# Batch 1's tokens and gate logits from one product per tile, and the tile sums of the ranks on VectorE

## The chip, the cores and the metric

The kernel runs on one core of one Trainium2 chip. Times are device microseconds of that core (us); the profile describes one execution of the program. Engines are TensorE (PE; its weight loads are listed as PEld), VectorE (DVE), ScalarE (ACT), GpSimd (POOL) and SyncE (SP, which issues most of the DMAs).

## The reference

The input x is 2 batches of 128 channels by 32x32 places, so 1024 tokens of 128 channels for each batch. What is computed, cut to what matters:

```python
x = x + conv_attention(_ln_c(x), W, b)     # two softmax normalisations of a 1024x1024 matrix per batch
t = tokens(x)                              # (2, 1024, 128)
n = layernorm(t)                           # per token
gate_logits = n @ Wg + bg                  # 8 experts
top_w, top_i = top_k(gate_logits, 2); top_w = softmax(top_w)
for e in range(8):
    h = gelu(n @ W1[e] + b1[e])            # 128 -> 512
    out = out + w_dense[:, e:e+1] * (h @ W2[e] + b2[e])
t = t + out
```

Only the two chosen experts of a token have a weight other than zero, so the kernel computes those two alone.

## The kernel before, in words

**Stages.** x stays in SBUF as channels by tokens, 8 tiles of 128 tokens for each batch. Attention of batch 0 runs first (0 to 67 us), then attention of batch 1 (to 112 us), with the routing of batch 0's tokens put between its steps. Then comes the expert stage: 46 expert tiles of 128 rows, 23 for each batch (`TB` = 23, `G` = 46), each one with a single expert. Tiles 0 to 22 are batch 0's. While they are computed, batch 1's tokens are routed; tiles 23 to 45 are batch 1's. Last come the weighting of the results, a transpose back and the output.

**Routing a batch** has these links, each waiting for the one before. `route_tokens` on PE (L512) transposes the 8 tiles of x to tokens by channels, into the two PSUM banks of `ps_a`. DVE takes statistics of each token (`route_stats`, L943; `route_moments`), then a reciprocal square root in some ten small operations (`route_seed`, `route_rstd`, L972). `route_gate` on PE (L523) multiplies the same 8 tiles of x by the centred gate weights `gate_wc`, 8 columns each, into `gate_bank` in `ps_o`; DVE copies the logits out (`route_gate`, L985) and scales them, finds the best two and marks them in `chosen` (`route_pick`, L989). `route_rank` on PE (L531) counts, with ones and with a triangle of ones, how many tokens before each token chose the same expert: one product inside the tile, and eight products that add up the earlier tiles. `route_slots` on DVE (L1018) turns these ranks into row numbers in DRAM, `slot_of`. ACT writes the normalised tokens (`route_norm`, L741), POOL scatters them to DRAM with 16 indirect DMAs (`scatter_x`, L395), and SP loads them back, a tile at a time (L308).

**The order of work is written out by hand**, for every engine, as one loop over p = 0 to 47 of the expert stage. In step p, PE runs `hidden(p)` (four products, L631), `tokens(p + 2)` (a transpose, L549) and `outputs(p - 1)` (four products, L640). Each of these products appears as two instructions. After `hidden(0)` and `tokens(2)` comes `route_tokens(1)` (p = 0), after `outputs(0)` comes `route_gate(1)` (p = 1), after `outputs(3)` comes `route_rank(1)` (p = 4). DVE runs in step p: `add_bias(p - 2)` (L1138, frees the output bank that `outputs(p)` will write), `first_weights(p + 2)` (L1063, copies the expert's first weights to where `hidden(p + 2)` reads them), and in `within` (L1156) the routing of batch 1:

```python
if (p, place) == (0, 1): route_stats(b, 0)
elif (p, place) == (1, 1): route_stats(b, 1); route_moments(b); route_seed(b); route_rstd(); route_gate(b)
elif (p, place) == (2, 0): route_pick(b, 0); route_pick(b, 1)
elif (p, place) == (2, 1): add_bias(1); route_pick(b, 2); route_pick(b, 3)
elif (p, place) == (5, 0): route_slots(b)
```

The waits that tie them: `hidden(g)` waits for `first_weights(g)` and for ACT's copy of the tokens; `outputs(g)` waits for ACT's `gelu(g)` and for `add_bias(g - 2)`. Most routing operations on DVE go through `chained` (L935), which waits until the operation before has finished. ACT runs `gelu(p)`, `copy_tokens(p + 2)` and, for p = 2 to 5, two `route_norm` each. POOL scatters the results of the first four tiles, then batch 1's tokens, then the other results.

Of the kernel before, what the change touches and what calls it, by code (L numbers as in the profile page):

```python
# [9 lines left out]
ALU = mybir.AluOpType  # L10
ACT = mybir.ActivationFunctionType
# [7 lines left out]
def metaformer_block(  # L19
# [36 lines left out]
    with ExitStack() as ctx:  # L56
        def sb(name, shape, dt=F32):
            return ctx.enter_context(nc.sbuf_tensor(name, shape, dt))
# [11 lines left out]
        qk_bias_s = sb("qk_bias_s", [P, 2])  # L70
        v_bias = sb("v_bias", [P, C])
        gate_w_sb = sb("gate_w_sb", [P, E])
        gate_wc = sb("gate_wc", [P, E])
        gate_b_sb = sb("gate_b_sb", [P, E])
        ident = sb("ident", [P, P])
        ones = sb("ones", [P, P])
        mean_w = sb("mean_w", [P, P])
        before = sb("before", [P, P])
# [44 lines left out]
        map_f = sb("map_f", [1, TB])  # L123
        tile_map = sb("tile_map", [1, G], I32)
        slot_of = sb("slot_of", [P, B, TOP, NT], I32)

        w1_sb = sb("w1_sb", [P, E, H + HT])
        w1_now = sb("w1_now", [P, RING, H + HT])
# [2 lines left out]
        b2_sb = sb("b2_sb", [P, E, C])  # L131


        rstd0, rvar0 = (seeds[:, k * N:(k + 1) * N].rearrange("p (h n) -> p h n", n=HALF) for k in range(2))
        xf_rows = seeds[:, :].rearrange("p (k t c) -> p k t c", k=TOP, c=C + 1)
        xs_sb = qk_hi.bitcast(F32)[:, :, :, :].rearrange("p b w n -> p (b w n)")[:, 0:ROWS * (C + 1)].rearrange("p (r c) -> p r c", c=C + 1)
# [60 lines left out]
        def tile(i):  # L197
            return slice(i * P, (i + 1) * P)
# [17 lines left out]
        MIX_FIRST = 37  # L216
        MAP_READY = TB - LOOK
        STEPS = G + 2
        N_CONSTS = 1 + NT + TB + 2 * E + (E - 1) + 2


        LOG, SLOT, SEL1, SEL2, TMP, TMP2 = range(6)
# [2 lines left out]
        def mix_bank(b, q):  # L225

            return (ps_a if b == 0 or q < 2 else ps_h)[:, q % 2, 0:N // QUARTERS]
# [6 lines left out]
        def y_of(b, k, i):  # L234

            return y_tok[b][:, k, i * QUARTERS // NT, i % (NT // QUARTERS), :]

        def token_bank(g):

            return ps_h[:, g, 0:P] if g < 2 else ps_x  # L240
# [18 lines left out]

        gate_bank = ps_o[:, 0, 0:NT * E]  # L260


        rank_bank = ps_a[:, 1, 0:(NT + 1) * E]

        def experts_of(engine, tiles, expert):

# [61 lines left out]
        def _(pool):  # L328
            pool.memset(mean_w[:, :], 1.0 / C).then_inc(norm_consts, 1)
            pool.memset(eps_col[:, :], EPS_C).then_inc(norm_consts, 1)  # L330
            pool.memset(ident[:, :], 0.0).then_inc(zeroed, 1)
            pool.memset(ones[:, :], 1.0).then_inc(before_set, 1)
            pool.memset(before[:, :], 0.0).then_inc(zeroed, 1)
            pool.memset(e_upto[:, :, :], 0.0).then_inc(zeroed, 1)
# [10 lines left out]
                pool.memset(tile_nos[:, i:i + 1], float(i)).then_inc(consts_set, 1)  # L345
            for e in range(E):
                pool.memset(e_nos[:, e:e + 1], float(e)).then_inc(consts_set, 1)
            pool.wait_ge(zeroed, 4)
            pool.affine_select(out=ident[:, :], in_=ident[:, :], compare_op=ALU.not_equal, fill=1.0, base=0,
                               pattern=[[-1, P]], channel_multiplier=1).then_inc(consts_set, 1)  # L350

            pool.affine_select(out=before[:, :], in_=before[:, :], compare_op=ALU.is_ge, fill=1.0, base=0,
# [69 lines left out]
        def _(pe):  # L422
# [56 lines left out]
            def col_logits(b, i):  # L479

                if i >= 2:
                    pe.wait_ge(negz_done, b * NT + i - 1)
                for k in range(NT):
                    if i < 2:
                        pe.wait_ge(row_min_done, b * NT + (NT if i == 1 else max(k + 1, NT - 1)))
                    mm = pe.transpose(ps_s[:, i % 2, k // (NT // 2), tile(k % (NT // 2))], s_rows[:, k, tile(i)], ident[:, :])  # L486
                mm.then_inc(col_mm, 1)

            def spread_lse(b, part):
                pe.wait_ge(row_lse_done, 2 * b + part + 1)  # L490
                for i in LSE_PARTS[part]:
                    j = b * NT + i
                    mm = pe.transpose(ps_o[:, i // (NT // 2), tile(i % (NT // 2))],
                                      row_lse[:, j:j + 1].to_broadcast([P, P]), ident[:, :])
                mm.then_inc(lse_mm, 1)

            def plan_v(b, i):
# [8 lines left out]
                mm.then_inc(pv_mm, 1)  # L506


            def by_token(i):
                return ps_a[:, i // (NT // 2), tile(i % (NT // 2))]  # L510

            def route_tokens(b):  # L512
                pe.wait_ge(t_done, 2 * (b + 1))
                if b == 0:
                    pe.wait_ge(qk_full, 2 * N_X)
                    pe.wait_ge(v_done, N_X)
                else:
                    pe.wait_ge(slots_done, b)
                for i in range(NT):
                    mm = pe.transpose(by_token(i), x_sb[:, b, tile(i)], ident[:, :])  # L520
                mm.then_inc(t_tr, 1)

            def route_gate(b):  # L523
# [7 lines left out]
            def route_rank(b):  # L531

                pe.wait_ge(sel_done, b + 1)
                pe.wait_ge(xf_done, 2 * b + 1)
                pe.matmul(rank_bank[:, E:], ones_r[:, :], chosen[:, :], start=True, stop=False)
                pe.matmul(rank_bank[:, 0:E], before_r[:, :], chosen[:, 0:E], start=False, stop=False)
                pe.matmul(rank_bank[:, E:NT * E], before_r[:, :], chosen[:, E:], start=False, stop=False)
                for t in range(2, NT + 1):
                    mm = pe.matmul(rank_bank[:, t * E:], ones_r[:, :], chosen[:, 0:(NT + 1 - t) * E], start=False, stop=(t == NT))
                mm.then_inc(rank_mm, 1)  # L540


            def tokens(g):
                pe.wait_ge(xs_in[g % ROWS], g // ROWS * 16 + 16)
                if g < 2:
                    pe.wait_ge(negz_done, B * NT - 1)
                else:
                    pe.wait_ge(xt_done, g)
                pe.transpose(token_bank(g), xs_sb[:, g % ROWS, 0:C], ident[:, :]).then_inc(xs_tr, 1)  # L549

            def keep_warm(products, out):

# [58 lines left out]
            def mix(b, q):  # L611

                pe.wait_ge(combined, mixed(b, q))
                if b == 0 and q >= 2:
                    pe.wait_ge(out_done, mixed(0, q - 2))
                if b == 1 and q < 2:
                    pe.wait_ge(out_done, mixed(0, q + 2))
                for i in quarter_tiles(q):
                    mm = pe.transpose(mix_bank(b, q)[:, tile(i % (NT // QUARTERS))], y_of(b, 1, i), ident[:, :])
                mm.then_inc(mix_mm, 1)  # L620

            def hidden(g):
# [27 lines left out]
            for p in range(STEPS):  # L650
                if p < G:
                    hidden(p)
                if p == 0:
                    pe.wait_ge(t_done, 2 * B - 1)
                if p + 2 < G:
                    tokens(p + 2)
                if 1 <= p <= G:
                    outputs(p - 1)
                if p == 4:
                    route_rank(B - 1)  # L660
                if p == 0:
                    route_tokens(B - 1)
                if p == 1:
                    route_gate(B - 1)
                if p == MAP_READY:
                    pe.wait_ge(map_done, B)
                if p in MIXES:
                    mix(0, MIXES.index(p))
                experts_of(mybir.EngineType.PE, range(p + LOOK, min(p + LOOK + 1, G)), expert)
# [4 lines left out]
        def _(act):  # L674
# [66 lines left out]
            def route_norm(b, i):  # L741

                if i == NT // 2:
                    if b == 0:
                        act.wait_ge(norm_done, N_X)
                    else:
                        act.wait_ge(scattered[0], 16 * TOP * NT)
                    act.wait_ge(rstd_done, b + 1)
                rstd, shift = rsq[:, 1, :], rsq[:, 3, :]
                ins = act.activation(xf_rows[:, 0, i, 0:C], ps_a[:, i // (NT // 2), tile(i % (NT // 2))], ACT.Identity,  # L750
                                     bias=shift[:, i:i + 1], scale=rstd[:, i:i + 1])
                if i in (NT // 2 - 1, NT - 1):
                    ins.then_inc(xf_done, 1)
# [84 lines left out]
        def _(dve):  # L838
# [98 lines left out]
                steps[0] += 1  # L937
                op(*args).then_inc(route_step, 1)

            def by_token(i):  # L940
                return ps_a[:, i // (NT // 2), tile(i % (NT // 2))]

            def route_stats(b, half):  # L943

                if half == 0:
                    dve.wait_ge(t_tr, b + 1)
                for i in range(half * NT // 2, (half + 1) * NT // 2):
                    ins = dve.bn_stats(stats[:, i, :], by_token(i))
                steps[0] += 1
                ins.then_inc(route_step, 1)  # L950

# [31 lines left out]
                return a.unsqueeze(2).to_broadcast([P, NT, E])  # L983

            def route_gate(b):  # L985
                dve.wait_ge(gate_mm, b + 1)
                dve.tensor_copy(gl[:, LOG].rearrange("p t e -> p (t e)"), gate_bank).then_inc(gate_copied, 1)

            def route_pick(b, part):  # L989

# [27 lines left out]
            def route_slots(b):  # L1018
                tiles, ends, base = (tiles_e[:, k, :] for k in range(3))
                in_expert, total = rank_bank[:, 0:NT * E].rearrange("p (t e) -> p t e", e=E), rank_bank[:, NT * E:]  # L1020
                dve.wait_ge(rank_mm, b + 1)
                chained(dve.tensor_tensor, cmp[:, :, :], total.unsqueeze(2).to_broadcast([P, E, NT]),
                        tile_starts[:, :].unsqueeze(1).to_broadcast([P, E, NT]), ALU.is_gt)
                chained(dve.tensor_reduce, tiles, cmp[:, :, :], AX.X, ALU.add)
# [226 lines left out]
```

## Time and profile before

| what | value |
|---|---|
| time, median of 3 runs (lowest, highest) | 222.28 us (221.52, 224.15) |
| the profiled execution: time, span | 221.81 us, 220.0 us |
| PE, PEld busy | 195.0 us (89%), 157.4 us (72%) |
| DVE busy | 128.5 us (58%) |
| ACT busy | 132.8 us (60%) |
| POOL busy | 85.2 us (39%) |
| granted TensorE clock, mean | 0.97 of full speed |

The span is what the profile covers, from the first to the last instruction; 1.8 us of the execution's time lie around it. Times such as "112.80" are us from the start of the span. Busy time is the union of the times in which an engine had an instruction running; two instructions of one engine can overlap, so the distance from one start to the next start, not the length of one, says how fast a run of them goes.

### The profile page before, as it was taken

What the parts mean: (1) busy time and instruction counts of PE and PEld (TensorE: products, weight loads), DVE (VectorE), ACT (ScalarE), POOL (GpSimd) and SP (SyncE); (2) the same over time, 40 slices, a digit from 0 to 9 for tenths busy, and PEclk for the clock granted to TensorE, in tenths of its full rate; (3) what the DMA queues carried; (4) which work ended last, traced back from release to release, by engine and by line L of the source; (5) the groups of instructions that cost most, each with busy time, mean ns of one, the idle gap of its engine ahead of it and who ended that gap; (6) DMA issues with size and microseconds to landing.
All of it is one profiled execution on the core that took longest, in us unless ns stands there. A gap on an engine that the chain in (4) does not pass through costs nothing.

```text
span 220.0 us, 4447 instructions
## 1 busy us (share of the span) xinstructions
PE 195.0 (89%) x1274; PEld 157.4 (72%) x1274; DVE 128.5 (58%) x403; ACT 132.8 (60%) x361; POOL 85.2 (39%) x167
## 2 busy tenths in 40 slices
PE   3897999799999994699999999999999999999222
PEld 0374886465548764566479999999999999999111
DVE  0275897788749897877468873333333334664224
ACT  2358497876462568544645876667766666676222
POOL 8300000000000506776000477777777777554300
PEclk9999999999999999999999999999999999999755
DMA  4999997000000001111461111114443461121262
GB/s 136 283 185 148 263 333 307 4 1 0 0 3 0 0 0 41 48 48 60 100 142 37 30 60 48 53 58 124 122 111 102 125 207 52 43 77 39 85 191 95
DMA packets 24744, 20.69 MB, mean 94 GB/s; under 512 B 3889, under 2 KB 20529, under 8 KB 24721
## 3 DMA queue, kind: packets, MB, share of 16 engines
q1 hardware_dynamic: 21648, 15.21, 28.1%
q0 software_dynamic: 2496, 5.13, 7.3%
q8 instruction: 11, 0.18, 0.4%
q10 hardware_dynamic: 576, 0.08, 0.2%
q14 instruction: 13, 0.10, 0.2%
HBM read 11.19 MB, written 9.21 MB: 93 GB/s over the span
## 4 chain that ended last, share of the span: by engine, by line
PE 73%; DVE 10%; issue 6%; DMA 5%; ACT 3%; SPq 1%; POOL 0%; POOLq 0%; DVEq 0%; ACTq 0%
PE ps_s L631 19%; PE ps_s L640 18%; PE ps_o L504 12%; PE ps_s L462 5%; PE ps_s L486 5%; DMA conv_wt_sb<-conv_wt 2%; PE ps_o L549 2%; DMA lse_bc<-ys_scratch 2%; PE ps_a L432 2%; DVE s_rows L890 2%; PE ps_o L462 2%; PE ps_a L444 2%; PE ps_o L554 1%; ACT qk_hi L704 1%; ACT qk L708 1%
## 5 line engine op out<-in xcount | busy, mean ns | idle before, releaser
L806 ACT ACTIVATE plan<-ps_s,w_now 128x128 f32<-128x128 f32 x184 | 52.6, 369 | 30.5 <-PE ps_s L631 30.4
L408 POOL DMA_INDIRECT ys_scratch<-s_rows,qk_hi x46 | 44.5, 968 | 38.7 <-DVE s_rows L1138 28.3
L631 PE MATMUL ps_s<-xt_sb,w_now 128*128 128x128 f32 x368 | 49.2, 277 | 0.0
L640 PE MATMUL ps_s<-w_sb,plan 128*128 x368 | 48.9, 276 | 0.2 <-ACT plan L806 0.2
L631 PEld LDWEIGHTS ps_s<-xt_sb,w_now 128*128 128x128 f32 x368 | 44.8, 192 | 0.6 <-DVE w_now L1063 0.2
L640 PEld LDWEIGHTS ps_s<-w_sb,plan 128*128 128x128 f32 x368 | 44.7, 192 | 0.6 <-issue 0.4
L1138 DVE TENSOR_TENSOR s_rows<-ps_s,b_sb 128x128 f32<-128x128 f32 x46 | 13.4, 291 | 44.2 <-PE ps_s L640 43.8
L402 POOL DMA_INDIRECT xs_scratch<-seeds,slot_of x32 | 30.9, 967 | 17.0 <-issue 9.5
L504 PE MATMUL ps_o<-plan,vs_sb 128*128 128x512 f32 x64 | 30.6, 600 | 2.2 <-ACT plan L738 1.8
L715 ACT ACTIVATE plan<-s_rows,row_min 128x1024 f32<-128x1024 f32 x16 | 18.4, 1152 | 14.7 <-DVE s_rows L890 14.0
L738 ACT ACTIVATE plan<-negz,col_min 128x1024 f32<-128x1024 f32 x16 | 18.3, 1146 | 12.5 <-PE ps_o L504 8.2
L486 PEld LDWEIGHTS ps_s<-ident,s_rows 128*128 128x128 f32 x128 | 14.6, 141 | 11.2 <-issue 5.3
L913 DVE CUSTOM_DVE_ANT_0 negz<-ps_s,lse_bc 128x1024 f32<-128x1024 f32 x16 | 19.4, 1222 | 5.5 <-PE ps_s L486 5.1
L1063 DVE COPY w_now<-w_sb 128x516 f32 x46 | 20.2, 440 | 1.1 <-issue 1.1
L486 PE MATMUL ps_s<-ident,s_rows 128*128 128x128 f32 x128 | 16.6, 274 | 4.2 <-DVE s_rows L890 3.2
L504 PEld LDWEIGHTS ps_o<-plan,vs_sb 128*128 128x128 f32 x64 | 10.9, 190 | 12.2 <-issue 9.8
L390 POOL IOTA seeds<- 128x8 int32 x2 | 0.2, 148 | 44.9 <-DVE xn L857 44.9
L890 DVE TENSOR_SCALAR_CACHE_REDUCE s_rows<-ps_s 128x1024 f32<-128x1024 f32 x12 | 14.6, 1224 | 1.5 <-PE ps_s L462 0.6
L799 ACT ACTIVATE xt_sb<-ps_o 128x128 f32<-128x128 f32 x44 | 13.0, 295 | 0.0
L549 PE MATMUL ps_o<-ident,qk_hi 128*128 128x128 f32 x44 | 12.1, 274 | 0.0
L428 PE MATMUL ps_a<-x_sb,mean_w 128*128 128x512 f32 x8 | 6.2, 863 | 3.5 <-DMA x_sb<-x 3.5
L279 DVE TENSOR_TENSOR qk_lo<-qk,qk_hi 128x512 fp32r<-128x512 f32 x8 | 5.5, 691 | 6.1 <-ACT qk L708 6.1
(152 smaller groups left out, 243.5 us busy)
## 6 DMA issues: line engine op xcount, KB each, us to landing
w_sb<-w SPq DMA_DIRECT2D x2, 2048.0 KB, 17.0
qk_hi<-xs_scratch SPq DMA_DIRECT2D x46, 64.5 KB, 2.0
xs_scratch<-negz SPq DMA_DIRECT2D x2, 774.0 KB, 12.5
xs_scratch<-lse_bc SPq DMA_DIRECT2D x2, 709.5 KB, 14.5
x_sb<-x SPq DMA_DIRECT2D x4, 256.0 KB, 4.8
negz<-ys_scratch SPq DMA_DIRECT2D x4, 256.0 KB, 4.0
lse_bc<-ys_scratch SPq DMA_DIRECT2D x4, 256.0 KB, 4.1
ys_scratch<-s_rows,qk_hi POOLq DMA_INDIRECT x46, 2.3
```

The costliest lines, as they stand in the source:

```text
L402: pool.indirect_dma_start((xs0_dram, xs1_dram)[b], bass.IndirectOffsetOnAxis(slot_of[:, b, k, i:i + 1], 0), xf_rows[:, k, i, :], None).the ...
L408: pool.indirect_dma_start((ys0_dram, ys1_dram)[g // TB], bass.IndirectOffsetOnAxis(xs_sb[:, g % ROWS, C:C + 1].bitcast(I32), 0), ys_sb[:, ...
L486: mm = pe.transpose(ps_s[:, i % 2, k // (NT // 2), tile(k % (NT // 2))], s_rows[:, k, tile(i)], ident[:, :])
L504: mm = pe.matmul(ps_o[:, h, :], vs_sb[:, j % 2, :], plan[:, j % 2, cols(h)], start=(i == 0), stop=(i == NT - 1))
L631: mm = pe.matmul(ps_h[:, g % 2, tile(k)], w1_now[:, g % RING, tile(k)], xt_sb[:, g % 2, :], start=True, stop=True)
L640: mm = pe.matmul(ps_y[:, g % 2, :], act_g[:, g % 4, tile(k)], w2_sb[:, bass.ds(expert[g], 1), k, :].rearrange("p o c -> p (o c)"), start=( ...
L715: act.activation(plan[:, j % 2, :], s_rows[:, j % NT, :], ACT.Exp, bias=row_min[:, j:j + 1], scale=-1.0, accum_out=row_sum[:, j:j + 1])\
L738: act.activation(plan[:, j % 2, :], negz[:, j % 2, :], ACT.Exp, bias=col_min[:, j:j + 1], scale=-1.0, accum_out=col_sum[:, j:j + 1]).then_ ...
L806: ins = act.activation(act_g[:, g % 4, tile(k)], ps_h[:, g % 2, tile(k)], ACT.Gelu, bias=w1_now[:, g % RING, H + k:H + k + 1])
L890: dve.tensor_scalar(s_rows[:, j % NT, :], row_buf(j % NT).rearrange("p h n -> p (h n)"), 0.0, BIG, ALU.add, ALU.min, accum_out=row_min[:, ...
L913: dve.tensor_tensor_reduce(out=negz[:, j % 2, :], in0=ps_s[:, j % 2].rearrange("p h n -> p (h n)"), in1=lse_bc[:, j // NT, :], scale=1.0, ...
L1063: dve.tensor_copy(w1_now[:, g % RING, :], w1_sb[:, bass.ds(expert[g], 1), :].rearrange("p o h -> p (o h)"))\
```

## The change

- `ident` (128 columns) and `gate_wc` (8 columns) become two parts of one tile `ident_gate`. For batch 1, `route_tokens` is no longer a transpose but a matmul of each tile of x with all 136 columns. It leaves the transposed tile and its 8 gate logits side by side in PSUM, three tiles in a bank: tiles 0 to 2 and 5 to 7 in `ps_a`, tiles 3 and 4 in `ps_o`.
- PE's `route_gate(1)` is gone. DVE's `route_gate(1)` copies the logits from three banks with three copies.
- `route_rank(1)` has two products in place of ten: the sums of each tile and the ranks inside each tile.
- DVE's `route_slots(1)` gets five chained operations ahead of the others: a copy of the sums, three additions of shifted copies (by 1, 2 and 4 tiles), and the addition of the ranks inside the tile. They work on `ahead`, whose leading part POOL sets to zero at the start.
- ACT's `route_norm` waits, for batch 1, for the copy of the logits too. Batch 0 is computed as before.

```diff
-        ident = sb("ident", [P, P])
+        ident_gate = sb("ident_gate", [P, P + E])
...
+        ahead = sb("ahead", [P, 2, NT // 2 + NT, E])
...
+        ident, gate_wc = ident_gate[:, 0:P], ident_gate[:, P:P + E]
...
+        TOKEN_BANKS = [(ps_a[:, 0], range(0, 3)), (ps_o[:, 0], range(3, 5)), (ps_a[:, 1], range(5, NT))]
+        def with_gate(tiles_bank):
+            bank, tiles = tiles_bank
+            return bank[:, 0:len(tiles) * (P + E)].rearrange("p (t c) -> p t c", c=P + E)
...
+        rank1_bank = ps_a[:, 1, 0:2 * NT * E]
...
+            pool.memset(ahead[:, :, 0:NT // 2, :], 0.0).then_inc(consts_set, 1)
...
             def route_tokens(b):
...
-                    mm = pe.transpose(by_token(i), x_sb[:, b, tile(i)], ident[:, :])
+                    if b == 0:
+                        mm = pe.transpose(by_token(b, i), x_sb[:, b, tile(i)], ident)
+                    else:
+                        bank = next(k for k in TOKEN_BANKS if i in k[1])
+                        mm = pe.matmul(with_gate(bank)[:, i - bank[1].start, :], x_sb[:, b, tile(i)], ident_gate[:, :],
+                                       start=True, stop=True)
                 mm.then_inc(t_tr, 1)
...
             def route_rank(b):
                 pe.wait_ge(sel_done, b + 1)
                 pe.wait_ge(xf_done, 2 * b + 1)
+                if b == 1:
+                    pe.matmul(rank1_bank[:, NT * E:], ones_r[:, :], chosen[:, :], start=True, stop=True)
+                    pe.matmul(rank1_bank[:, 0:NT * E], before_r[:, :], chosen[:, :], start=True, stop=True).then_inc(rank_mm, 1)
+                    return
...
-                if p == 1:
-                    route_gate(B - 1)
...
                         act.wait_ge(scattered[0], 16 * TOP * NT)
+                        act.wait_ge(gate_copied, B)
...
             def route_gate(b):
...
+                    for bank in TOKEN_BANKS:
+                        ins = dve.tensor_copy(gl[:, LOG, bank[1].start:bank[1].stop, :], with_gate(bank)[:, :, P:])
+                    ins.then_inc(gate_copied, 1)
...
                 dve.wait_ge(rank_mm, b + 1)
+                if b == 1:
+                    low = NT // 2
+                    here, there = ahead[:, 0], ahead[:, 1]
+                    chained(dve.tensor_copy, here[:, low:, :], rank1_bank[:, NT * E:].rearrange("p (t e) -> p t e", e=E))
+                    for by in (1, 2, 4):
+                        chained(dve.tensor_tensor, there[:, low:, :], here[:, low:, :], here[:, low - by:low - by + NT, :], ALU.add)
+                        here, there = there, here
+                    total = here[:, low + NT - 1, :]
+                    chained(dve.tensor_tensor, there[:, low:, :], rank1_bank[:, 0:NT * E].rearrange("p (t e) -> p t e", e=E),
+                            here[:, low - 1:low - 1 + NT, :], ALU.add)
+                    in_expert = there[:, low:, :]
```

## Rows read from the trace of the kernel before

**Rows 1.** Page, chain of waits that ended last: shares of the span by line.

```profile
PE ps_s L631 19%; PE ps_s L640 18%; PE ps_o L504 12%; PE ps_s L462 5%; PE ps_s L486 5%; DMA conv_wt_sb<-conv_wt 2%; PE ps_o L549 2%; DMA lse_bc<-ys_scratch 2%; PE ps_a L432 2%; DVE s_rows L890 2%; PE ps_o L462 2%; PE ps_a L444 2%; PE ps_o L554 1%; ACT qk_hi L704 1%; ACT qk L708 1%
```

**Rows 2.** Windows: stretch, length, busy us (instructions) by engine, clock, DMA.

```profile
140.00:160.00 20.00, 20.00 (x181) 20.00 (x180) 7.23 (x22) 13.39 (x53) 15.25 (x16) 1.00 0.34 95
```

**Rows 3.** Timeline of PE, 112 to 129: start, length, line, tiles, count.

```profile
112.80 1.09 PE L520 MATMUL ps_a<-ident,x_sb 128*128 128x128 f32 x8 [0.27 <-DVE x_sb L1131]
...
115.62 1.85 PE L528 MATMUL ps_o<-gate_wc,x_sb 128*128 128x8 f32 x16
117.33 1.14 PE L631 MATMUL ps_s<-xt_sb,w_now 128*128 128x128 f32 x8
...
120.31 1.06 PE L640 MATMUL ps_s<-w_sb,plan 128*128 x8
121.30 1.16 PE L631 MATMUL ps_s<-xt_sb,w_now 128*128 128x128 f32 x8
...
124.34 1.14 PE L631 MATMUL ps_s<-xt_sb,w_now 128*128 128x128 f32 x8
...
128.23 1.13 PE L631 MATMUL ps_s<-xt_sb,w_now 128*128 128x128 f32 x8
```

**Rows 4.** Timeline of DVE, 113 to 131, the same columns.

```profile
113.93 0.89 DVE L948 BATCH_NORM_STATS2 stats<-ps_a 128x6 f32<-128x128 f32 x4 [0.85 <-PE ps_a L520]
...
119.16 0.22 DVE L987 COPY gl<-ps_o 128x64 f32<-128x64 f32 x1
119.55 0.29 DVE L1138 TENSOR_TENSOR s_rows<-ps_s,b_sb 128x128 f32<-128x128 f32 x1 [0.18 <-PE ps_s L640]
...
120.27 0.64 DVE L999 MAX8 top<-gl 128x8 f32<-128x8 f32 x8
120.83 0.42 DVE L1063 COPY w_now<-w_sb 128x516 f32 x1
...
123.45 0.43 DVE L1063 COPY w_now<-w_sb 128x516 f32 x1 [0.24 <-issue]
...
125.06 0.22 DVE L938 TENSOR_TENSOR cmp<-ps_a,tile_starts 128x64 f32<-128x64 f32 x1
125.31 0.22 DVE L938 TENSOR_REDUCE tiles_e<-cmp 128x8 f32<-128x64 f32 x1
...
126.67 0.28 DVE L1032 TENSOR_REDUCE slot_of<-gl 128x16 int32<-128x128 f32 x1
126.87 0.60 DVE L1063 COPY w_now<-w_sb 128x516 f32 x1
...
130.06 0.29 DVE L1138 TENSOR_TENSOR s_rows<-ps_s,b_sb 128x128 f32<-128x128 f32 x1 [0.30 <-issue]
```

**Rows 5.** Timeline of ACT, 119 to 122, the same columns.

```profile
119.68 0.84 ACT L750 ACTIVATE seeds<-ps_a,rsq 128x128 f32<-128x128 f32 x2
120.40 1.15 ACT L806 ACTIVATE plan<-ps_s,w_now 128x128 f32<-128x128 f32 x4
```

**Rows 6.** Timelines of POOL, SP, PE: batch 1's scatter, loads, tile 23; page, DMA issues.

```profile
127.55 0.96 POOL L402 DMA_INDIRECT xs_scratch<-seeds,slot_of  x1 [0.30 <-issue]
...
148.85 20.73 SPq L308 DMA_DIRECT2D qk_hi<-xs_scratch  x21
...
155.94 0.27 PE L549 MATMUL ps_o<-ident,qk_hi 128*128 128x128 f32 x1
...
qk_hi<-xs_scratch SPq DMA_DIRECT2D x46, 64.5 KB, 2.0
```

**Rows 7.** The page's granted clock in 40 slices; timeline of PE at three places.

```profile
PEclk9999999999999999999999999999999999999755
...
85.16 0.98 PE L486 MATMUL ps_s<-ident,s_rows 128*128 128x128 f32 x7 [3.01 <-DVE s_rows L890]
...
199.33 0.38 PE L619 MATMUL ps_a<-ident,negz 128*128 128x128 f32 x2
...
213.09 0.69 PE L619 MATMUL ps_a<-ident,lse_bc 128*128 128x128 f32 x2 [8.22 <-DVE lse_bc L1205]
```

More of the change, by code:

```diff
@@ L72, in metaformer_block @@
         gate_w_sb = sb("gate_w_sb", [P, E])
-        gate_wc = sb("gate_wc", [P, E])
         gate_b_sb = sb("gate_b_sb", [P, E])
-        ident = sb("ident", [P, P])
+        ident_gate = sb("ident_gate", [P, P + E])
         ones = sb("ones", [P, P])
@@ L218, in metaformer_block @@
         STEPS = G + 2
-        N_CONSTS = 1 + NT + TB + 2 * E + (E - 1) + 2
+        N_CONSTS = 2 + NT + TB + 2 * E + (E - 1) + 2
         LOG, SLOT, SEL1, SEL2, TMP, TMP2 = range(6)
@@ L260, in metaformer_block, with by_token @@
         gate_bank = ps_o[:, 0, 0:NT * E]
+        TOKEN_BANKS = [(ps_a[:, 0], range(0, 3)), (ps_o[:, 0], range(3, 5)), (ps_a[:, 1], range(5, NT))]
+        def with_gate(tiles_bank):
+            bank, tiles = tiles_bank
+            return bank[:, 0:len(tiles) * (P + E)].rearrange("p (t c) -> p t c", c=P + E)
+        def by_token(b, i):
+            if b == 0:
+                return ps_a[:, i // (NT // 2), tile(i % (NT // 2))]
+            bank = next(n for n, (_, tiles) in enumerate(TOKEN_BANKS) if i in tiles)
+            return with_gate(TOKEN_BANKS[bank])[:, i - TOKEN_BANKS[bank][1].start, 0:P]
         rank_bank = ps_a[:, 1, 0:(NT + 1) * E]
+        rank1_bank = ps_a[:, 1, 0:2 * NT * E]
         def experts_of(engine, tiles, expert):
@@ L330, in _ @@
             pool.memset(eps_col[:, :], EPS_C).then_inc(norm_consts, 1)
-            pool.memset(ident[:, :], 0.0).then_inc(zeroed, 1)
+            pool.memset(ident, 0.0).then_inc(zeroed, 1)
             pool.memset(ones[:, :], 1.0).then_inc(before_set, 1)
@@ L347, in _ @@
                 pool.memset(e_nos[:, e:e + 1], float(e)).then_inc(consts_set, 1)
+            pool.memset(ahead[:, :, 0:NT // 2, :], 0.0).then_inc(consts_set, 1)
             pool.wait_ge(zeroed, 4)
-            pool.affine_select(out=ident[:, :], in_=ident[:, :], compare_op=ALU.not_equal, fill=1.0, base=0,
+            pool.affine_select(out=ident, in_=ident, compare_op=ALU.not_equal, fill=1.0, base=0,
                                pattern=[[-1, P]], channel_multiplier=1).then_inc(consts_set, 1)
@@ L485, in col_logits @@
                         pe.wait_ge(row_min_done, b * NT + (NT if i == 1 else max(k + 1, NT - 1)))
-                    mm = pe.transpose(ps_s[:, i % 2, k // (NT // 2), tile(k % (NT // 2))], s_rows[:, k, tile(i)], ident[:, :])
+                    mm = pe.transpose(ps_s[:, i % 2, k // (NT // 2), tile(k % (NT // 2))], s_rows[:, k, tile(i)], ident)
                 mm.then_inc(col_mm, 1)
@@ L493, in spread_lse @@
                     mm = pe.transpose(ps_o[:, i // (NT // 2), tile(i % (NT // 2))],
-                                      row_lse[:, j:j + 1].to_broadcast([P, P]), ident[:, :])
+                                      row_lse[:, j:j + 1].to_broadcast([P, P]), ident)
                 mm.then_inc(lse_mm, 1)
@@ L506, in plan_v @@
                 mm.then_inc(pv_mm, 1)
-            def by_token(i):
-                return ps_a[:, i // (NT // 2), tile(i % (NT // 2))]
             def route_tokens(b):
@@ L519, in route_tokens @@
                 for i in range(NT):
-                    mm = pe.transpose(by_token(i), x_sb[:, b, tile(i)], ident[:, :])
+                    if b == 0:
+                        mm = pe.transpose(by_token(b, i), x_sb[:, b, tile(i)], ident)
[3 more added lines that the diff above has]
+                                       start=True, stop=True)
                 mm.then_inc(t_tr, 1)
@@ L548, in tokens @@
                     pe.wait_ge(xt_done, g)
-                pe.transpose(token_bank(g), xs_sb[:, g % ROWS, 0:C], ident[:, :]).then_inc(xs_tr, 1)
+                pe.transpose(token_bank(g), xs_sb[:, g % ROWS, 0:C], ident).then_inc(xs_tr, 1)
             def keep_warm(products, out):
@@ L618, in mix @@
                 for i in quarter_tiles(q):
-                    mm = pe.transpose(mix_bank(b, q)[:, tile(i % (NT // QUARTERS))], y_of(b, 1, i), ident[:, :])
+                    mm = pe.transpose(mix_bank(b, q)[:, tile(i % (NT // QUARTERS))], y_of(b, 1, i), ident)
                 mm.then_inc(mix_mm, 1)
@@ L747, in route_norm @@
                         act.wait_ge(scattered[0], 16 * TOP * NT)
+                        act.wait_ge(gate_copied, B)
                     act.wait_ge(rstd_done, b + 1)
                 rstd, shift = rsq[:, 1, :], rsq[:, 3, :]
-                ins = act.activation(xf_rows[:, 0, i, 0:C], ps_a[:, i // (NT // 2), tile(i % (NT // 2))], ACT.Identity,
+                ins = act.activation(xf_rows[:, 0, i, 0:C], by_token(b, i), ACT.Identity,
                                      bias=shift[:, i:i + 1], scale=rstd[:, i:i + 1])
@@ L938, in chained @@
                 op(*args).then_inc(route_step, 1)
-            def by_token(i):
-                return ps_a[:, i // (NT // 2), tile(i % (NT // 2))]
             def route_stats(b, half):
@@ L947, in route_stats @@
                 for i in range(half * NT // 2, (half + 1) * NT // 2):
-                    ins = dve.bn_stats(stats[:, i, :], by_token(i))
+                    ins = dve.bn_stats(stats[:, i, :], by_token(b, i))
                 steps[0] += 1
@@ L985, in route_gate @@
             def route_gate(b):
-                dve.wait_ge(gate_mm, b + 1)
-                dve.tensor_copy(gl[:, LOG].rearrange("p t e -> p (t e)"), gate_bank).then_inc(gate_copied, 1)
+                if b == 0:
+                    dve.wait_ge(gate_mm, b + 1)
+                    dve.tensor_copy(gl[:, LOG].rearrange("p t e -> p (t e)"), gate_bank).then_inc(gate_copied, 1)
+                else:
+                    for bank in TOKEN_BANKS:
+                        ins = dve.tensor_copy(gl[:, LOG, bank[1].start:bank[1].stop, :], with_gate(bank)[:, :, P:])
+                    ins.then_inc(gate_copied, 1)
             def route_pick(b, part):
```

## The prediction

> **What bounds the kernel now.** I read the page's chain of waits first [rows 1]: the two products of the expert stage on PE (L631, L640) are its largest lines, 19% and 18% of the span. The windows view then shows that stage in the steady state: from 140 to 160 PE is busy 20.00 of 20.00 us, DVE 7.23 [rows 2]. A step has 17 PE instructions (8, 1 and 8); from `hidden(5)` at 124.34 to `hidden(7)` at 128.23 are two steps of 1.94 us, 0.114 an instruction [rows 3]. What PE loses before this stretch is never won back; what it gains there moves the end.
>
> The change sits earlier, between 112 and 130, so I laid the timelines of PE and DVE beside each other [rows 3, 4]. There the picture is another one. Four pairs of rows are to be seen:
>
> - PE's `outputs(2)` starts at 120.31; the `add_bias(0)` that it needs ran from 119.55 to 119.84. Slack 0.47.
> - PE's `hidden(4)` starts at 121.30; its `first_weights(4)` ran from 120.83 to 121.25. PE starts 0.05 us after DVE: no slack.
> - `hidden(5)` starts at 124.34; `first_weights(5)` ended at 123.45 + 0.43 = 123.88. Slack 0.46.
> - `hidden(7)` starts at 128.23; `first_weights(7)` ended at 126.87 + 0.60 = 127.47. Slack 0.76.
>
> DVE starts at 113.93, released by the last transposed tile, and from there to 130.06 its longest stops in these rows are 0.18, 0.24 and 0.30 us, at the register loads between steps. So in this stretch PE and DVE run neck and neck, and DVE is a chain that begins when `route_tokens` ends. The gate products, which PE does until 117.33, end 1.8 us before DVE copies them at 119.16: they are not on DVE's chain.
>
> **The change part by part.**
>
> *Token products.* The 8 transposes are one instruction each, and DVE's statistics wait for the last of them: eight take 1.09 us, one alone 0.27 [rows 3, 6], so they are (1.09 - 0.27) / 7 = 0.117 apart. A matmul of this type is two instructions, as L528 shows with 16 for 8 products [rows 3]. The price of 136 columns isn't in the trace. From below it is the 8-column gate product, (117.33 - 115.62) / 16 = 0.107 per instruction; from above the transposes' 0.117 times 136/128 = 0.124. The expert stage's 128-column instructions go at 0.114; I take that, as the nearest in width and kind. 16 x 0.114 = 1.82 in place of 8 x 0.117 = 0.94: DVE's chain starts **0.9 us later** (0.8 to 1.0).
>
> *Gate products* gone: PE gets back 1.71 us [rows 3], after the token products have taken 0.9. `hidden(2)` starts near 116.5 in place of 117.33. That brings nothing while `outputs(2)` and `hidden(4)` wait for DVE.
>
> *Gate copies.* Three for one, not chained. The eight independent MAX8 take 0.64 us [rows 4], so each one more costs some 0.07 to 0.08, a little more with 24 elements. Two more: **0.13 us** (0 if the 0.18 us stop behind the copy hides them, 0.5 if each costs the 0.25 of a chained one, below).
>
> The Trainium skill bears on this term, with a rule that speaks against the change: "VectorE: DVE Perf Modes", section "The DRAIN you can't avoid", says that the flush after each operation is paid with a semaphore or without, and "Rules for kernel authors" there asks for fewer operations. By it the two copies would cost 0.5. The MAX8 row, 0.08 apart, speaks against that for independent operations of this size.
>
> *Five operations in `route_slots`.* Each is 64 elements and chained; two such started 0.25 apart, 125.06 and 125.31 [rows 4]. 5 x 0.25 = **1.25 us** ahead of `slot_of` and `first_weights(7)`. Ends: 5 x 0.22 = 1.1 without the gap between them, 5 x 0.32 = 1.6 if each took the 0.28 of the 128-element one that writes `slot_of`, and the gap.
>
> *Rank products*: eight of ten are gone from PE, at the 0.107 of the other narrow products: 0.86 us back [rows 3]. They lie behind `outputs(3)`, and `hidden(5)` then waits for `first_weights(5)`.
>
> *The rest.* POOL's memset of `ahead` lies among its constants at the start, and PE waits for those only behind batch 0's eight row products (L578): nothing. Without that cover it would cost one small operation, which I bound by the 0.22 of a 64-element one on DVE. ACT's extra wait ends with the copies, at about 120.5; behind it on ACT stand two `route_norm` (0.84), then `gelu(3)` (1.15) [rows 5], which ends near 122.4; `outputs(3)` needs it at 123.4: nothing either, with 1.0 us of cover.
>
> **The sum, at each place where PE meets DVE.** DVE's slip is 0.9 + 0.13 = 1.03 up to `route_slots`, and 1.03 + 1.25 = 2.28 behind it.
>
> - `hidden(4)`: PE was released by DVE and has no slack: 121.25 + 1.03 + 0.05 = 122.33, or +1.03.
> - Then 17 instructions at 0.114 and two rank products at 0.107: 124.48. `first_weights(5)` ends at 123.88 + 1.03 = 124.91: `hidden(5)` at 124.96, +0.62.
> - `hidden(7)`: PE would be there at 128.23 + 0.62 = 128.85; `first_weights(7)` ends at 127.47 + 2.28 = 129.75: 129.80, or +1.57.
> - `outputs(7)` is the last close one: `add_bias(5)` ends at 130.35 + 2.28 = 132.63, PE gets there at about 131.2 + 1.57 = 132.8. From here DVE is ahead, and PE carries its delay through the back-to-back steps to the end.
>
> The 0.60 of `first_weights(7)` is longer than its usual 0.43, so 0.17 of it may go when its neighbours move; I take **+1.5 us**. With the ends of the terms it is +0.9 to +2.3. POOL's first scatter of batch 1 starts 1.8 to 2.4 us later than 127.55; its rows are loaded from 148.85 and the first tile is transposed at 155.94, while such a load takes 2.0 us [rows 6]. That leaves 5 us, and POOL slips at most 0.9 us more than PE: no new wait.
>
> Against the profiled execution, 221.81 + 1.5 = 223.3; against the median of the three runs, which is 0.47 higher, 223.8. I say **223.5 us**, between the two.
>
> **The rivals.**
>
> 1. *PE stays the bound.* If DVE's slip were hidden, PE would keep what it saves: 1.71 + 0.86 - 0.88 = 1.7, so 220.1 us. For it: PE is the longest part of the chain of waits, and it has 16 instructions less. Against it: the 0.05 us between `first_weights(4)` and `hidden(4)`. It needs DVE's slip under 0.1 us there, where the token products alone make 0.9. Chance 0.11.
> 2. *The granted clock falls, and it is clearly slower.* PE now gets pauses: 1.3 us ahead of `outputs(2)`, then 0.5, 0.5 and 0.9. If the clock fell to the lower level of 1.2 GHz for two steps, each pair of transposes shows what that costs: 0.69 for 0.38 [rows 7], a factor of 1.8, so 1.5 us per step: 3.0 more, 226.3 us. It decides if one of these pauses is enough. Against it: a pause of 3.01 us at 82 to 85 lies in slices at full clock; only the last three slices fall below [rows 7]. Chance 0.06.
> 3. *Each independent operation on DVE costs a whole chained slot.* Then the copies cost 0.5 and the slip is 0.4 larger at each meeting: +1.9, 223.9 us. Against it the MAX8 row. Chance 0.10. (The rule of the Trainium skill's "VectorE: DVE Perf Modes" named above would make it so.)
>
> **How the numbers follow.** The forecast has 0.73. Its own range, from the lowest run plus 0.9 to the median plus 2.3, is 222.4 to 224.6; rival 3 lies inside. That is 0.83 before any drift between sessions, so I widen it by 0.5 at either end, about the distance between the profiled execution and the median: 221.9 to 225.0. About 1% (2.2 us) is what can be told from no change here. Slower by more: rival 2, and the upper end of the forecast and of rival 3, 0.15. Faster by more: a part of rival 1, whose 1.7 us lie within 1%, 0.04. The same: 0.81.
>
> **What would show it.** After: DVE's statistics at about 114.8; `hidden(4)` near 122.3 and `hidden(7)` near 129.8, both right behind a `first_weights` copy; PE idle 1 us ahead of `outputs(2)` and again ahead of `hidden(7)`; then steps of 1.9 us as before, and the end 1.5 us later. It is wrong if `hidden(7)` starts before 128.2, if the token products take under 1.2 us, if the five operations are under 1 us together, or if PE waits for rows of batch 1 near 157.

## The result and the profile after

The changed kernel takes 223.46 us (median of 11 runs), the kernel before 221.75 us (median of 11 runs). The ratio is 1.0095, with a 95% interval of 1.0053 to 1.0136: slower by 1.2 to 3.0 us, which is by about as much as was forecast (223.5 us, +1.5). The ratio leaves out runs in a slower state (225.76, 339.41 and 507.99 us of the changed kernel's 11), and so isn't the quotient of the two medians, 1.0077.

Chain of waits that ended last, shares of the span by engine, from the page of the kernel before (first row) and of the changed one (second row): TensorE's share went from 73% to 67%, VectorE's from 10% to 14%.

```profile
PE 73%; DVE 10%; issue 6%; DMA 5%; ACT 3%; SPq 1%; POOL 0%; POOLq 0%; DVEq 0%; ACTq 0%
...
PE 67%; DVE 14%; issue 7%; DMA 5%; ACT 4%; SPq 1%; POOL 0%; DVEq 0%; POOLq 0%; ACTq 0%
```

In the profiled execution of the changed kernel batch 1's token products start 1.20 us later than in the one of before, in a part that the change doesn't touch (the reason comes with e6 and e7). So positions are compared from that start on: 112.80 before [rows 3], 114.00 after. PE's timeline after (start, length, line, tiles, count, idle time before and its releaser):

```profile
114.00 0.96 PE L538 MATMUL ps_a<-ident_gate,x_sb 128*128 128x136 f32 x6 [0.27 <-DVE x_sb L1166]
114.80 0.63 PE L538 MATMUL ps_o<-ident_gate,x_sb 128*128 128x136 f32 x4
115.26 0.86 PE L538 MATMUL ps_a<-ident_gate,x_sb 128*128 128x136 f32 x6
115.96 1.05 PE L654 MATMUL ps_s<-xt_sb,w_now 128*128 128x128 f32 x8
...
122.34 1.15 PE L663 MATMUL ps_s<-w_sb,plan 128*128 x8 [1.43 <-DVE s_rows L1173]
123.54 1.16 PE L654 MATMUL ps_s<-xt_sb,w_now 128*128 128x128 f32 x8
...
126.17 1.16 PE L654 MATMUL ps_s<-xt_sb,w_now 128*128 128x128 f32 x8 [0.32 <-DVE w_now L1098]
...
130.87 1.16 PE L654 MATMUL ps_s<-xt_sb,w_now 128*128 128x128 f32 x8 [0.64 <-DVE w_now L1098]
...
133.76 0.27 PE L572 MATMUL ps_o<-ident_gate,qk_hi 128*128 128x128 f32 x1
134.10 1.15 PE L663 MATMUL ps_s<-w_sb,plan 128*128 x8
135.09 1.08 PE L654 MATMUL ps_s<-xt_sb,w_now 128*128 128x128 f32 x8
```

PE, which had no such pause in [rows 3], now stops three times for VectorE with a releaser named: ahead of `outputs(2)` (122.34), `hidden(5)` (126.17) and `hidden(7)` (130.87). `hidden(4)` at 123.54 and `outputs(7)` at 134.10 are short stops of the same kind, of about 0.2 us against PE's usual steps, with no releaser in their rows. VectorE's timeline after, the same columns:

```profile
116.16 0.70 DVE L967 BATCH_NORM_STATS2 stats<-ps_a 128x6 f32<-128x128 f32 x3 [1.87 <-PE ps_a L538]
...
121.40 0.18 DVE L1010 COPY gl<-ps_a 128x24 f32<-128x24 f32 x1
121.49 0.17 DVE L1010 COPY gl<-ps_o 128x16 f32<-128x16 f32 x1
121.57 0.17 DVE L1010 COPY gl<-ps_a 128x24 f32<-128x24 f32 x1
121.80 0.29 DVE L1173 TENSOR_TENSOR s_rows<-ps_s,b_sb 128x128 f32<-128x128 f32 x1
...
123.08 0.41 DVE L1098 COPY w_now<-w_sb 128x516 f32 x1
...
127.29 0.21 DVE L960 COPY ahead<-ps_a 128x64 f32<-128x64 f32 x1
127.53 0.74 DVE L960 TENSOR_TENSOR ahead<-ahead 128x64 f32<-128x64 f32 x3
128.31 0.23 DVE L960 TENSOR_TENSOR ahead<-ps_a,ahead 128x64 f32<-128x64 f32 x1
128.57 0.23 DVE L960 TENSOR_TENSOR cmp<-ahead,tile_starts 128x64 f32<-128x64 f32 x1
...
130.39 0.42 DVE L1098 COPY w_now<-w_sb 128x516 f32 x1
...
133.56 0.29 DVE L1173 TENSOR_TENSOR s_rows<-ps_s,b_sb 128x128 f32<-128x128 f32 x1 [0.30 <-issue]
```

The chain to be seen: the statistics wait 1.87 us for the joined products; the five operations on `ahead` run from 127.29 to 128.57 ahead of the old work of `route_slots`; the weight copy at 130.39 ends at 130.81, and `hidden(7)` starts at 130.87.

D is the distance from the first token product to `hidden(9)`. It is 132.10 - 112.80 = 19.30 us before (its `hidden(9)` is the first row below) and 135.09 - 114.00 = 21.09 after: **1.79 us were lost in this stretch**. Up to the last `outputs`, 203.71 before and 206.78 after, the loss is 1.87: PE doesn't win it back. With 1.20 in front and 0.37 less in the last part it makes the 2.7 us between the two spans (220.0 and 222.7).

```profile
132.10 1.06 PE L631 MATMUL ps_s<-xt_sb,w_now 128*128 128x128 f32 x8
...
203.71 1.15 PE L640 MATMUL ps_s<-w_sb,plan 128*128 x8 [0.21 <-ACT plan L806]
```

```profile
206.78 1.15 PE L663 MATMUL ps_s<-w_sb,plan 128*128 x8 [0.21 <-ACT plan L828]
```

(PE's timelines: `hidden(9)` and the last `outputs` of the kernel before, then the last `outputs` of the changed one.)

### The profile page after: what moved, and what is told of

The parts are those of the page before. It is cut to its first block, busy times and chain, and to the rows that moved or that the text cites. A ratio compares the mean times of both kernels' runs of the same rounds, so it can differ in the third digit from the quotient of the medians.

```text
span 222.7 us, 4422 instructions
## 1 busy us (share of the span) xinstructions
PE 195.5 (88%) x1258; PEld 157.3 (71%) x1258; DVE 129.3 (58%) x410; ACT 132.7 (60%) x361; POOL 85.6 (38%) x168
## 4 chain that ended last, share of the span: by engine, by line
PE 67%; DVE 14%; issue 7%; DMA 5%; ACT 4%; SPq 1%; POOL 0%; DVEq 0%; POOLq 0%; ACTq 0%
PE ps_s L654 16%; PE ps_s L663 16%; PE ps_o L521 11%; PE ps_s L479 5%; PE ps_s L503 5%; DMA conv_wt_sb<-conv_wt 2%; DVE s_rows L912 2%; PE ps_a L449 2%; PE ps_o L479 2%; DMA lse_bc<-ys_scratch 2%; PE ps_o L572 2%; PE ps_a L461 2%; DVE stats L967 1%; PE ps_o L577 1%; PE ps_o L510 1%
## 5 line engine op out<-in xcount | busy, mean ns | idle before, releaser
L503 PEld LDWEIGHTS ps_s<-ident_gate,s_rows 128*128 128x128 f32 x128 | 14.8, 143 | 10.8 <-issue 5.3
L503 PE MATMUL ps_s<-ident_gate,s_rows 128*128 128x128 f32 x128 | 17.1, 279 | 3.8 <-DVE s_rows L912 3.2
L1098 DVE COPY w_now<-w_sb 128x516 f32 x46 | 19.7, 430 | 1.1 <-issue 1.1
L572 PE MATMUL ps_o<-ident_gate,qk_hi 128*128 128x128 f32 x44 | 12.1, 274 | 0.0
L479 PE MATMUL ps_s<-qk_hi 128*128 128x512 f32 x24 | 7.8, 408 | 1.3 <-DVE qk_lo L295 1.3
```

The costliest lines, as they stand in the source:

```text
L479: mm = pe.matmul(out[:, h, :], a[:, b, stat, tile(i)], c[:, b, mov, cols(h)], start=(part == 0), stop=(part == 2))
L1098: dve.tensor_copy(w1_now[:, g % RING, :], w1_sb[:, bass.ds(expert[g], 1), :].rearrange("p o h -> p (o h)"))\
```

## The experiments

The theory: VectorE's chain is what PE waits for, and the change makes it longer at two places. The rivals: PE is the bound by its number of products; or the loss is elsewhere.

**One half alone, e1.** The joined product and its copies, with the ten rank products as before:

```diff
-                if b == 1:
-                    pe.matmul(rank1_bank[:, NT * E:], ones_r[:, :], chosen[:, :], start=True, stop=True)
...
-                if b == 1:
-                    low = NT // 2
...
-                    in_expert = there[:, low:, :]
```

> Only the joined product and its three logit copies; the ranks with ten products and without VectorE's sums, as before. Distance D from the start of batch 1's token products to hidden(9): 19.30 us before (112.80 to 132.10), 21.09 after (114.00 to 135.09). Theory (VectorE's chain starts 0.9 later and has two copies more, and the expert stage waits for it): hidden(4) 1.03 late, then TensorE carries it, D = 20.3, +1.0 us. Rival (TensorE stays the bound): 1.71 - 0.88 = 0.8 us of products less, D = 18.5, -0.8 us. Rival (the change costs nothing here, the time came from elsewhere): D = 19.3.

Measured: 222.7 us, ratio 1.0068 (1.0037 to 1.0100). D = 132.75 - 112.45 = 20.30, the 1.0 us of the theory to a tenth. PE's timeline of e1:

```profile
112.45 0.96 PE L538 MATMUL ps_a<-ident_gate,x_sb 128*128 128x136 f32 x6 [0.27 <-DVE x_sb L1151]
...
120.78 1.15 PE L659 MATMUL ps_s<-w_sb,plan 128*128 x8 [1.42 <-DVE s_rows L1158]
121.98 1.16 PE L650 MATMUL ps_s<-xt_sb,w_now 128*128 128x128 f32 x8
...
132.75 1.06 PE L650 MATMUL ps_s<-xt_sb,w_now 128*128 128x128 f32 x8
```

The pause of 1.42 ahead of `outputs(2)` is there without the sums. PE has 8 instructions less than before and is slower: the count of products doesn't decide.

**The other half alone, e2.** Tokens and gate as before, the sums on VectorE as after:

```diff
+                if b == 1:
+                    pe.matmul(rank1_bank[:, NT * E:], ones_r[:, :], chosen[:, :], start=True, stop=True)
+                    pe.matmul(rank1_bank[:, 0:NT * E], before_r[:, :], chosen[:, :], start=True, stop=True).then_inc(rank_mm, 1)
+                    return
...
+                    for by in (1, 2, 4):
+                        chained(dve.tensor_tensor, there[:, low:, :], here[:, low:, :], here[:, low - by:low - by + NT, :], ALU.add)
```

> Only the sums of the ranks on VectorE (two products in place of ten, five chained operations); tokens by transpose and gate products as before. Theory: the five operations take 1.27 and delay first_weights(7) and add_bias(5) by that; of it 0.7 were slack at hidden(7) and 0.6 at outputs(7), so D = 19.95, +0.65 us. Rival (TensorE stays the bound): 0.86 us of products less, D = 18.4, -0.9 us. Rival (nothing): D = 19.3.

Measured: 222.59 us, ratio 1.0067 (1.0038 to 1.0096). D = 132.91 - 112.85 = 20.06, 0.76 more than before. PE's timeline of e2:

```profile
112.85 1.09 PE L523 MATMUL ps_a<-ident,x_sb 128*128 128x128 f32 x8 [0.27 <-DVE x_sb L1149]
...
128.68 1.16 PE L638 MATMUL ps_s<-xt_sb,w_now 128*128 128x128 f32 x8 [0.62 <-DVE w_now L1081]
...
131.92 1.15 PE L647 MATMUL ps_s<-w_sb,plan 128*128 x8
132.91 1.07 PE L638 MATMUL ps_s<-xt_sb,w_now 128*128 128x128 f32 x8
```

The five operations alone put the wait of 0.62 ahead of `hidden(7)`. The losses of the halves, 1.00 and 0.76, add up to 1.76; together they lost 1.79.

**The late start taken away, e3.** The changed kernel, with a signal behind the first bank of three tiles:

```diff
+                        if i == TOKEN_BANKS[0][1].stop - 1:
+                            mm.then_inc(t_tr, 1)
                 mm.then_inc(t_tr, 1)
...
-                if half == 0:
-                    dve.wait_ge(t_tr, b + 1)
+                if half == 0 or b == 1:
+                    dve.wait_ge(t_tr, b + 1 + half)
```

> The changed kernel, with one more signal: VectorE's statistics start when the first three tiles (the first bank) are there, not all eight. Theory: this gives back the 0.9 us by which VectorE's chain started later, and nothing else: hidden(4) is 0.1 late in place of 1.03, but the five operations still delay hidden(7) and outputs(7): D = 20.1, +0.8 us against before and 1.0 less than the changed kernel. Rival (the start of the chain does not matter, the five operations alone do): D stays at 21.1. Rival (the whole loss comes from the late start): D = 18.4 to 19.3.

Measured: 222.3 us, ratio 1.0040 (1.0006 to 1.0074). D = 132.42 - 112.25 = 20.17. VectorE starts at 113.25, 1.00 us behind the first product (2.16 in the changed kernel), and 0.92 of the 1.79 come back. Of the 0.87 left, 0.76 is what the sums alone cost in e2, and 0.11 was already there at `hidden(4)` (120.86 - 112.25 = 8.61, against 8.50 before). PE's first product and `hidden(9)`, then VectorE's first statistics:

```profile
112.25 0.96 PE L538 MATMUL ps_a<-ident_gate,x_sb 128*128 128x136 f32 x6 [0.26 <-DVE x_sb L1169]
...
132.42 1.07 PE L656 MATMUL ps_s<-xt_sb,w_now 128*128 128x128 f32 x8
```

```profile
113.25 0.69 DVE L970 BATCH_NORM_STATS2 stats<-ps_a 128x6 f32<-128x128 f32 x3 [0.72 <-PE ps_a L538]
```

**The same work in another order, e4.** On top of e3 (several calls stand on one line here):

```diff
+                elif p == 1:
+                    route_stats(b, 1); route_moments(b); first_weights(4); route_seed(b); add_bias(0); route_rstd(); route_gate(b)
+                elif p == 2:
+                    add_bias(1); first_weights(5); route_pick(b, 0); route_pick(b, 1)
+                elif p < 8:
+                    if p == 5: route_slots(b, 0)
+                    add_bias(p - 1); first_weights(p + 3)
+                    if p == 3: route_pick(b, 2); route_pick(b, 3)
+                    if p == 4: copy_normed(b, 0)
+                    if p == 5: route_slots(b, 1)
...
-                if p == 4:
+                if p == 5:
                     route_rank(B - 1)
...
-                if 2 <= p < 6:
+                if 3 <= p < 7:
```

(the last two on PE and ACT; the second copy of the tokens and the map run in steps 8 to 10)

> The same work as e3, but VectorE gets its order written anew for steps 0 to 10: add_bias and first_weights one step earlier than due, the slots in two parts with one add_bias and one first_weights between them, the second copy of the tokens and the map moved to steps 8 to 10; TensorE's two rank products and ScalarE's route_norm one step later. Theory (VectorE's order, not its amount of work, is what the expert stage waits for): TensorE no longer waits, so the 1.7 us of products that the change removes are gained: D = 17.6 to 17.9, -1.5 us against before (220.2 if before is 221.8). Batch 1's first scatter then starts about 1.2 us later against TensorE's work; the rows of tile 23 still come 2 us ahead of need. Rival (VectorE has too much work in this stretch whatever the order): D of 19.3 or more, no gain. Rival (rows of batch 1 come too late): hidden(21) to hidden(23) wait, and part of the gain is lost there.

Measured: 220.22 us, ratio 0.9941 (0.9913 to 0.9968): 0.3 to 0.9% faster than before. D = 130.62 - 113.06 = 17.56, 1.74 less than before:

```profile
113.06 0.96 PE L538 MATMUL ps_a<-ident_gate,x_sb 128*128 128x136 f32 x6 [0.27 <-DVE x_sb L1174]
...
130.62 1.06 PE L656 MATMUL ps_s<-xt_sb,w_now 128*128 128x128 f32 x8
```

Within D PE no longer waits for VectorE: the starts of `hidden(1)` to `hidden(9)` are 1.89 to 1.97 us apart, and 2.17 where the two rank products stand between. The list of its waits from 112 to 205 (engine, line, what it waited for, us in total, times, longest) has VectorE only ahead of the token products, where D begins:

```profile
PE ps_a L538 <- DVE x_sb L1174: 0.3, 1, 0.3
PE ps_s L665 <- ACT plan L830: 0.2, 1, 0.2
```

VectorE isn't less busy in the same 20 us of the span: the windows view from 112 to 132 (stretch, length, busy us of PE, PEld, DVE, ACT, POOL, clock, DMA) has DVE at 17.61 us in e4, first row, and at 16.07 in the changed kernel, second row. PE is at 19.73 in place of 17.29, at the same clock:

```profile
112.00:132.00 20.00, 19.73 (x174) 19.41 (x173) 17.61 (x98) 14.56 (x55) 6.06 (x7) 1.00 0.16 42
```

```profile
112.00:132.00 20.00, 17.29 (x141) 16.02 (x140) 16.07 (x90) 11.83 (x43) 4.79 (x5) 1.00 0.21 50
```

No wait for the rows of tile 23 is in the list: they came in time, though POOL's first scatter, which waits for `slot_of`, started at 129.16, 16.10 us behind the first token product (127.55, 14.75 us before).

**The order without the change, e5.** The order of e4 on the kernel before, with its transposes, gate products and ten rank products:

```diff
+                elif p < early:
+                    add_bias(p - 1)
+                    first_weights(p + 3)
...
+                    if p == 5:
+                        route_slots(b)
```

> The kernel before with e4's order of work (VectorE's steps 0 to 10, the ranks and route_norm one step later) and none of the change: transposes, gate products, ten rank products, no sums on VectorE. It tells whether e4 is faster by its order or by the products that the change removes. Theory (TensorE was already back to back before, so an order can give back only the 0.1 us at hidden(4)): D = 19.2, 0.0 to -0.2 us. Rival (the order alone makes e4's gain): D = 17.6, -1.5 us.

Measured: 221.66 us, ratio 0.9994 (0.9963 to 1.0025): no difference. D = 132.28 - 113.20 = 19.08, 0.22 less. So 1.52 of e4's 1.74 us come from the products that the change removes, and the order is what lets them count; 0.22 the order gives by itself.

```profile
113.20 1.10 PE L520 MATMUL ps_a<-ident,x_sb 128*128 128x128 f32 x8 [0.27 <-DVE x_sb L1131]
...
132.28 1.09 PE L631 MATMUL ps_s<-xt_sb,w_now 128*128 128x128 f32 x8
```

**The pause at 82 us, e6 and e7.** e6 is e4, e7 the kernel before, each with

```diff
+                if b + 1 == B:
+                    pe.wait_ge(xf_done, 2)
+                    keep_warm(11, ps_a[:, 0, 2 * P:3 * P])
                 for i in range(2):
                     col_logits(b, i)
```

Both put 11 idle products, whose result nothing reads, where PE waits for VectorE's last row of batch 1. The reason for it stands in the changed kernel's profile. The windows view of PE (stretch, length, busy us, granted clock, DMA share, GB/s):

```profile
86.00:88.00 2.00, 1.84 (x13) 0.76 0.24 74
88.00:90.00 2.00, 2.00 (x12) 0.50 0.11 33
90.00:92.00 2.00, 1.38 (x10) 0.89 0.20 66
```

Behind the pause of 3 us that [rows 7] show at full clock before, the clock fell to half here, for some 3.5 us. The way from the last row product of batch 1 to the token products took 31.28 us before and 32.37 after: this is the 1.2 us in front, of which what lies ahead of that product makes 0.1. The other profiles agree: the way took 31.26 to 31.28 us in the three in which the clock stayed full (the kernel before, e1, e6), and 32.36 to 33.27 in the six in which it fell. The last row product in PE's timelines, first of the kernel before, then of the changed one:

```profile
81.52 0.63 PE L462 MATMUL ps_s<-qk_hi,qk_lo 128*128 128x512 f32 x2
```

```profile
81.63 0.63 PE L479 MATMUL ps_s<-qk_hi,qk_lo 128*128 128x512 f32 x2
```

> e4 with 11 idle products on TensorE (mean_w times mean_w, into a bank that nothing reads any more) in the 3.0 us pause at 82 us, in which TensorE waits for VectorE's last row of batch 1. In some profiles so far the granted clock fell to half behind this pause (changed kernel, e2, e3, e4), in others it did not (before, e1); the stretch to the token products then took 32.37 us in place of 31.28. Theory (the pause lets the clock fall in part of the executions, and that has nothing to do with the change): granted clock 1.00 from 80 to 100, the stretch at 31.3, D as in e4 (17.6), and the median 0.3 to 0.8 us under e4's, 1.8 us under before. Rival (the products delay batch 1's transposes): no gain or some tenths slower than e4.

Measured: e6 218.6 us, ratio to the kernel before 0.9895 (0.9841 to 0.9949). Its clock is full from 80 to 100 and the way takes 111.63 - 80.37 = 31.26 us; D = 129.17 - 111.63 = 17.54.

```profile
80.00:100.00 20.00, 17.22 (x107) 1.00 0.14 44
```

> The kernel before with the same 11 idle products in the pause at 82 us and nothing else. Theory (the clock falls there in part of its executions too): granted clock 1.00 from 80 to 100, 0.2 to 0.7 us under before, D = 19.3. Rival (the clock falls there only in the changed kernel and its relatives): same as before within 0.1 us.

Measured: e7 221.33 us, ratio 0.9979 (0.9949 to 1.0008): no difference shown, and its profile went against the theory. The clock stayed full behind the filled pause, but fell behind the next short ones, and the way took 113.58 - 80.60 = 32.98 us:

```profile
90.00:91.00 1.00, 0.85 (x8) 1.00 0.20 66
91.00:92.00 1.00, 0.40 (x1) 0.83 0.18 62
92.00:93.00 1.00, 1.00 (x2) 0.50 0.02 4
93.00:94.00 1.00, 1.00 (x2) 0.50 0.20 66
```

So the clock falls between 82 and 92 us in some executions, and the way is 1.1 to 2.0 us longer when it does. It doesn't take the change: e5, which is the kernel before up to the expert stage, shows it too, with 7 tenths in the slice from 82.6 to 88.1 us of its page:

```profile
PEclk9999999999999997999999999999999999999855
```

Whether 11 idle products help is not settled: e6's profile says so, e7's says no. What decides between the executions stays open, and so does whether the change makes the fall more frequent. e6 has the lowest median of all, from 6 runs and with the widest interval, which overlaps e4's; of the two faster versions only e4's gain is shown with its mechanism.

## Why the prediction was right, and where its steps missed

The mechanism, the sign and the size were as forecast: each half alone (e1, e2), the late start taken back (e3) and another order (e4) moved D by what VectorE's chain said. Step by step:

- *Token products, +0.9 for VectorE's start.* Measured from the first product to the statistics: 116.16 - 114.00 = 2.16, against 113.93 - 112.80 = 1.13 [rows 3, 4]: **1.03**. The first group of six instructions stands 0.80 from the next one, 0.133 each, where I had 0.114 for all; the next ten go at 0.116. The term was 0.1 short.
- *Gate copies, +0.13.* From the statistics to `add_bias(0)` it is 121.80 - 116.16 = 5.64, and 119.55 - 113.93 = 5.62 before: **0.02**. The three copies are 0.09 apart, but the stop of 0.18 behind the one copy [rows 4] took them in. The lower bound was the right end. The two misses cancel: 1.05 in place of 1.03, and `hidden(4)` came at +1.04 (123.54 - 114.00 = 9.54 against 8.50).
- *The rule weighed against this term*, that an operation without a semaphore costs as much as one with it ("VectorE: DVE Perf Modes", "The DRAIN you can't avoid", of the Trainium skill), isn't borne out by these copies: independent ones are 0.09 apart, chained ones of 64 elements 0.25. The same section of the Trainium skill also says that a next operation that nothing holds starts earlier; the prediction didn't weigh that, and the copies, 0.17 long and 0.09 apart, agree with it. Rival 3 falls by the same rows. The advice of the Trainium skill to have few operations ("VectorE: DVE Perf Modes", "Rules for kernel authors") holds all the same: the five chained ones cost their full price.
- *Five operations, 1.25.* Measured 128.57 - 127.29 = **1.28**.
- *`hidden(5)` +0.62, `hidden(7)` +1.4 to +1.57.* Measured 126.17 - 114.00 = 12.17 against 11.54, **+0.63**, and 130.87 - 114.00 = 16.87 against 15.43, **+1.44**. The copy ahead of it took 0.42 in place of 0.60 [rows 4], as allowed for.
- *`outputs(7)`: "PE gets there at about 132.8. From here DVE is ahead."* **This step failed.** PE was ready there at 133.87 (its transpose at 133.76 and 0.11 more), `add_bias(5)` ended at 133.56 + 0.29 = 133.85, and `outputs(7)` began at 134.10, another 0.23 late; ScalarE's `gelu(7)` had ended at 133.20. I had taken a start 0.05 behind VectorE's end for every wait, from the pair at `hidden(4)`. Behind `add_bias` it is 0.25, at `outputs(2)` too (121.80 + 0.29 = 122.09, and 122.34), so the slack of 0.47 there was 0.22. e2 and e3 show it at `outputs(7)` again: 131.67 and 131.92, 131.18 and 131.43. VectorE's slip wasn't larger than forecast: of the 0.35 between the +1.44 at `hidden(7)` and the +1.79 at `hidden(9)`, 0.23 are this stop, and 0.09 lie right behind it, where `outputs(7)` to `hidden(9)` took 0.99 in place of 0.90.
- *Rival 1*, PE as the bound, falls with e1 and e2. Made true by another order, it gives about what was worked out for it: 1.7 us, and e4's D is 1.74 shorter. That the two agree so closely is in part luck, since 0.22 of the 1.74 is the order's own (e5) and the products alone give 1.52: the token products cost 1.03 in place of 0.88.
- *Rival 2*, the clock. In the stage itself it stayed at 1.00 through all of PE's pauses (row of 112 to 132 above). But the row that I set against it, a 3.01 us pause at full clock, was one execution's: in the changed kernel the same pause was followed by half clock. The rival was wrong here, the argument against it too.
- *The level.* The 223.5 us fit the measured median partly by luck: the profile shows +1.8 from the stage, the medians differ by 1.7, and the clock's fall at 86 us goes with 1 to 2 us in single executions. What makes the difference of 0.37 in the last part wasn't looked into.

## What to carry to other kernels

Removing work from the busiest engine gains nothing where it starts its next piece right behind another engine's last operation: look for the pairs "ends here, starts there" in the stretch itself, since shares over the span hide them. A join that does two jobs in one product delays the job that others wait for; let the signal leave with its first part. And when both engines are full in a stretch, the order of the second one's work is the lever: serve what the first waits for ahead of what has slack later.

## What the runs showed of the hardware

- Up to 136 columns, their number hardly counts in an instruction of TensorE here: the gate products with 8 columns take 0.107 us per instruction, the products of the expert stage with 128 take 0.111 to 0.114, and the joined products with 136 take 0.116, behind a first group of six at 0.133.
- A wait of `outputs` on VectorE's end is followed by a start 0.25 us later, one of `hidden` 0.05 to 0.06 us later (twice and three times in the profile after; `outputs` six times in all with e1, e2 and e3). `outputs` takes an operand at an address from a register, `hidden` doesn't; that this is the cause wasn't tried.
- The granted clock may fall to half behind the same pause in one execution and stay full in another: of the seven profiles with the pause of 3.0 us unfilled, it stayed full from 80 to 100 us in two (the kernel before, e1) and fell in five (the changed kernel, e2 to e5).
